# A perceiver layer on eight cores: the fourth context tile of the next part is split one step earlier

**Trace summary.** How to read it: one execution, slowest core, us unless ns; L and a number is a source line. 1 busy time by engine, 2 the same in 40 slices (tenths; PEclk the granted TensorE clock), 3 DMA queues, 4 the chain that set the end, 5 groups by cost and what they waited for, 6 DMA issues and landing times. The chain is left out here.

```text
span 885.9 us, 14746 instructions; the slowest of 8 cores (877.1 to 885.9 us)
## 1 busy us (share of the span) xinstructions
PE 845.6 (95%) x4926; PEld 671.0 (76%) x4926; DVE 622.8 (70%) x1456; ACT 492.0 (56%) x1016; POOL 413.4 (47%) x446
## 2 busy tenths in 40 slices
PE   7878999999999999999999999999999999999997
PEld 6656777777787777777877777778777778777785
DVE  5675678888557788885577888865779787752443
ACT  3454177877342788773427887734277667631411
POOL 2346217777446277774462777734604432310012
PEclk9999999999999999999999999999999999999999
DMA  8614222223201223232012232320122331220720
GB/s 242 210 60 154 73 71 65 98 78 98 95 24 54 78 68 94 78 99 93 25 53 79 66 95 78 101 91 25 54 66 90 90 112 59 62 104 1 237 98 7
DMA packets 42203, 75.83 MB, mean 86 GB/s; under 512 B 4560, under 2 KB 16848, under 8 KB 41104
## 3 DMA queue, kind: packets, MB, share of 16 engines
q1 hardware_dynamic: 42128, 74.89, 27.5%
HBM read 64.26 MB, written 10.62 MB: 85 GB/s over the span
## 5 line engine op out<-in xcount | busy, mean ns | idle before, releaser
L998 DVE TENSOR_TENSOR x_pT_lo<-x_ps_pT,x_pT_hi 128x512 fp32r<-128x512 f32 x256 | 176.2, 688 | 78.1 <-ACT x_pT_hi L820 72.8
L820 ACT CAST x_pT_hi<-x_ps_pT 128x512 fp32r<-128x512 f32 x256 | 150.0, 586 | 114.4 <-PE x_ps_oT L655 104.0
L630 PE MATMUL x_ps_s<-x_kT_hi,x_q 128*128 128x512 f32 x496 | 207.3, 422 | 1.0 <-DVE x_max_new L982 0.6
L643 PE MATMUL x_ps_pT<-all_ident,all_p 128*128 128x128 f32 x1024 | 155.0, 274 | 5.4 <-DVE x_pT_lo L998 5.0
L643 PEld LDWEIGHTS x_ps_pT<-all_ident,all_p 128*128 128x128 f32 x1024 | 124.7, 140 | 45.2 <-DVE x_pT_lo L998 13.2
L805 ACT ACTIVATE all_p<-all_p,x_max_new 128x1024 f32<-128x1024 f32 x128 | 147.6, 1154 | 11.2 <-DVE x_max_new L982 11.2
L655 PE MATMUL x_ps_oT<-x_pT_hi,x_v_hi 128*128 128x512 f32 x256 | 121.7, 475 | 0.0
L630 PEld LDWEIGHTS x_ps_s<-x_kT_hi,x_q 128*128 128x128 f32 x496 | 93.8, 189 | 23.2 <-DVE x_max_new L982 3.4
L1173 POOL TENSOR_TENSOR x_tdelta<-x_tscale,x_tabs 128x512 bf16<-128x512 bf16 x48 | 58.0, 1208 | 96.2 <-DVE x_tscale L1004 95.6
L655 PE MATMUL x_ps_oT<-x_pT_lo,x_v_hi 128*128 128x512 f32 x256 | 101.2, 395 | 0.0
L982 DVE CUSTOM_DVE_ANT_0 all_p<-x_ps_s,all_mask,x_max_mid 128x512 f32<-128x512 f32 x120 | 88.8, 742 | 17.5 <-PE x_ps_s L630 17.5
(11 more groups left out here) (228 smaller groups left out, 1659.9 us busy)
## 6 DMA issues: line engine op xcount, KB each, us to landing
x_q<-q_dram SPq DMA_DIRECT2D x30, 512.0 KB, 4.4
all_tw<-in_ffn_w SPq DMA_DIRECT2D x48, 256.0 KB, 3.0
x_c_in<-in_context SPq DMA_DIRECT2D x32, 256.0 KB, 3.0
ternary_dram<-x_tr SPq DMA_DIRECT2D x48, 128.0 KB, 3.0
all_p<-in_Wq SPq DMA_DIRECT2D x4, 1024.0 KB, 13.8
q_dram<-x_q SPq DMA_DIRECT2D x8, 512.0 KB, 2.9
all_mask<-in_mask SPq DMA_DIRECT2D x8, 512.0 KB, 6.3
x_c_in<-in_Wo SPq DMA_DIRECT2D x8, 512.0 KB, 3.7
```

The lines of the kernel that those rows point to most:

```text
L630: last = nc.tensor.matmul(s_banks[score_bank(rank)][:, :], q[:, unit % 2, a, r * P:(r + 1) * P], b[:, u // QT, c * BANK:(c + 1) * BANK], s ...
L643: last = nc.tensor.transpose(ps_pT[n % 2][:, r * P:(r + 1) * P], p[:, u % 2, r, e * P:(e + 1) * P], ident[:, :])
L820: nc.scalar.copy(pT_hi[:, n % 2, :], ps_pT[n % 2][:, :]).then_inc(pT_hi_done, 1)
L998: nc.vector.tensor_tensor(pT_lo[:, n % 2, :], ps_pT[n % 2][:, :], f32(pT_hi[:, n % 2, :]), ALU.subtract).then_inc(pT_lo_done, 1)
```

**Starting point.**

| | before |
|---|---|
| time, median of three runs | 887.62 us |
| time of the profiled execution | 887.71 us |
| its span on the slowest core, core 6 | 885.9 us |
| span of the other cores | 877.1 to 883.4 us |
| TensorE matmul busy | 845.6 us, 95% |
| VectorE busy | 622.8 us, 70% |
| ScalarE busy | 492.0 us, 56% |
| GpSimd busy | 413.4 us, 47% |
| granted TensorE clock, core 6 | 0.991 |

**Reference program.**

```python
q = (hidden_states @ Wq + bq).reshape(b, s, NH, HD).transpose(0, 2, 1, 3)
k = (encoder_hidden_states @ Wk + bk).reshape(b, se, NKV, HD).transpose(0, 2, 1, 3)
v = (encoder_hidden_states @ Wv + bv).reshape(b, se, NKV, HD).transpose(0, 2, 1, 3)
k = jnp.repeat(k, GROUPS, axis=1)
v = jnp.repeat(v, GROUPS, axis=1)
q = _rmsnorm(q, qn_w)
k = _rmsnorm(k, kn_w)
scores = jnp.einsum('bhsd,bhed->bhse', q, k) * scale + attention_mask[:, None, :, :]
probs = jax.nn.softmax(scores.astype(jnp.float32), axis=-1).astype(q.dtype)
out = jnp.einsum('bhse,bhed->bhsd', probs, v)
```

```python
x = x + cross_attention(layernorm(x), context, mask)
x = x + differential_attention(layernorm(x))
x = x + ternary_ffn(layernorm(x))
```

**Change tried.** In the table `early`, C3 (the split of the fourth context tile of the next part) is moved from step 56 to the end of step 55. In step 56 it stood between R0 (bringing out the first value tile) and X1 (turning the second key tile). It now stands behind V0 (the value projection of the first tile) and ahead of step 56's T, W and H and of R0. It happens at the three boundaries between parts. ScalarE, VectorE and the load queue walk the list in this order; TensorE has no work for C, so the order of its own work is the same.

```diff
-    early = {47: "C0", 48: "C1", 49: "C2", 50: "K0", 52: "K1", 54: "X0 K2", 55: "V0", 56: "R0 C3 X1", 57: "K3",
+    early = {47: "C0", 48: "C1", 49: "C2", 50: "K0", 52: "K1", 54: "X0 K2", 55: "V0 C3", 56: "R0 X1", 57: "K3",
              58: "V1 C4 X2", 60: "V2 C5", 61: "X3 K4"}
```

**Effect.** New time over old: 0.9957, so close to no change.

The changed kernel takes 883.80 us (median of five runs) beside 888.19 us for the kernel before in the same comparison. The ratio is 0.9957, with a 95% interval of 0.9944 to 0.9970: 3.8 us less, between 2.7 and 5.0 us. One of the five runs took 977.01 us, with the cores of one die at a lower granted clock (0.81 to 0.84); the ratios leave such runs out on both sides, so the us worked out from a ratio here can differ by some tenths from the difference of two medians. The profiled execution took 883.24 us.

What follows compares the result with a forecast made beforehand. TensorE, busy 95% of the span, was taken to bound the kernel where the change acts. 887.6 minus 3 times 1.17 is 884.1 us, said as 884.3 for a little coming back; range 883.4 to 886.2.

Steps and rivals of the forecast that it cites:

- the three waits were at the three boundaries, 1.17 us each: Fourth tile's key projection waits for the low half once per part boundary; 3.5 us in three waits, one seen 1.17 us.
- the split fits into idle time of ScalarE and VectorE: After the first value tile: ScalarE's 0.64 us cast, then VectorE's 0.69 us subtraction, done near 592.6, before its job at 593.02.
- The forecast spare time of some 1.2 us: At the key projection: low half there at 592.6, TensorE ends issuing the weighted sum near 593.8, some 1.2 us to spare.
- ScalarE's new wait for the value projection holds nothing up: Nothing ScalarE is made to skip is due meanwhile; TensorE releases the next cast of transposed probabilities only at 592.40.
- the earlier loads and the earlier tiles of step 56 bring nothing: Context loads only start earlier; step 56's later casts and subtractions move up half a microsecond, which nothing on the path needs.
- the 881 us of a sum: Rival in the experiments, no chance given: earlier split brings something besides the wait, so both edits' gains add up to 881 us.
- each boundary is worth 1.17 us: At each of three part boundaries the key projection no longer waits: about 1.17 us less, 3 times 1.17 in all.
- a little comes back at the next part's first scores: At the next part's first scores a little may come back: 884.1 us becomes 884.3.
- The strongest way to no change: VectorE's subtractions or next part's first scores and exponentials give everything back, time stays 887.6 us; within 0.2%: chance 0.11.

Runs made afterwards that it cites:

- both: Kernel before, with the fourth tile's split moved to step 55 and its key projection moved to the end of step 58: 883.41 us, ratio 0.9953.

**Why the prediction was right: one wait, three times, carried to the end.**

**The main cause.** At each of the three boundaries between parts, TensorE stood still between the weighted sum of step 57 and the key projection of the fourth tile, because the low half of that tile wasn't out. Splitting the tile one step earlier took the distance between the two from 1.57 to 0.23 us. All edits of the list, side by side; the time is the median of the slowest core (the change was measured in a series of its own, beside 888.19 us for the kernel before), and the fourth column is TensorE's time on core 6 from the last matmul of step 57's weighted sum to the first of the second value projection, with the same TensorE work in it in every kernel:

| what stands where | time, us | wait for the low half that the profile shows, us, 3 boundaries | that stretch, us | less than before, times 3 | steadier stretch less by, us (median of 8 cores) |
|---|---|---|---|---|---|
| before | 888.03 | 3.5 | 5.58 | 0 | 0 |
| split in step 55 (the change) | 883.80 | 0 | 4.17 | 4.2 | 4.25 |
| split ahead of the value tile in step 56 | 885.38 | 2.2 | 5.16 | 1.3 | 1.35 |
| split behind the key tile in step 56 | 888.76 | 5.3 | 6.19 | -1.8 | -1.8 |
| key projection a step later, split as before | 884.34 | 0 | 4.45 | 3.4 | 3.45 |
| both | 883.41 | 0 | 4.27 | 3.9 | 4.0 |

The steadier stretch is a core's time from its first to its last copy of an output tile of parts 0 to 2, some 473 us with all three boundaries in it. The fourth column is the same within 0.02 us at all three boundaries and on all eight cores of each kernel. The last two columns agree within 0.1 us in every row: what TensorE loses or gains at a boundary reaches the end of the third one in full.

**That the three waits were at the three boundaries, 1.17 us each: right.** They are gone on the changed kernel, and moving the split by half a microsecond either way within step 56 moved them all to 2.2 and 5.3 us.

**That the split fits into idle time of ScalarE and VectorE: right.** ScalarE's cast began at 586.26 us, 0.09 us after the value projection, and VectorE's subtraction ended at 587.60, before its next job at 588.02. The forecast spare time of some 1.2 us came out as 1.12 us (the key projection starts at 588.72).

**That ScalarE's new wait for the value projection holds nothing up: right.** The next cast of probabilities still started when TensorE released it, with 0.52 us of idle time ahead of it.

**That the earlier loads and the earlier tiles of step 56 bring nothing: right.** With the split left in place, its loads with it, and only the key projection put a step later, the kernel took 884.34 us, and both edits together took 883.41 us, not the 881 us of a sum. With the split put behind the key tile, that tile came out as early as in the changed kernel, and the steadier stretch grew by 1.8 us.

**That each boundary is worth 1.17 us: undersized.** It was worth 1.41 us. The prediction took the idle time of the wait's row. That row counts from the end that the record gives to the matmul before, and a matmul is recorded 0.39 us long although the next starts 0.23 us behind it. From start to start the distance fell by 1.57 less 0.23, 1.34 us; the projection itself, from its first matmul to the next transpose, fell from 2.87 (595.06 to 597.93) to 2.80 us (588.72 to 591.52), as the second matmul of the projection started 0.31 us behind the first where the first had waited, and 0.23 us where it had not. Together 1.41 us, three times that 4.2 us, and not 3.5. The rows behind these sums, core 6 of the kernel before and then of the changed kernel:

```profile
595.37 0.39 PE L556 MATMUL x_ps_k<-x_w_lo,x_cT_hi 128*128 128x512 f32 x1
...
597.93 0.60 PE L643 MATMUL x_ps_pT<-all_ident,all_p 128*128 128x128 f32 x4
...
599.07 0.39 PE L556 MATMUL x_ps_v<-x_w_hi,x_cT_hi 128*128 128x512 f32 x1
```

```profile
588.95 0.39 PE L556 MATMUL x_ps_k<-x_w_lo,x_cT_hi 128*128 128x512 f32 x1
...
591.52 0.60 PE L643 MATMUL x_ps_pT<-all_ident,all_p 128*128 128x128 f32 x4
...
592.66 0.40 PE L556 MATMUL x_ps_v<-x_w_hi,x_cT_hi 128*128 128x512 f32 x1
```

The Trainium skill, TensorE: Matmul & The Clock Gate, in its step-by-step part on what happens when a matmul is issued, says that the drain of one matmul overlaps the fill of the next; the 0.39 us shown beside 0.23 us from start to start agree with that.

**That a little comes back at the next part's first scores: not seen.** The steadier stretch holds two such places and the waits at all three boundaries, and it fell by all of the 4.2 us. The two misses, 0.7 us too little and 0.2 us given back that wasn't, point the same way: 3.3 us less was forecast, and the ratio gives 3.8. The 4.2 us of the traces lie within its interval of 2.7 to 5.0 us.

**The strongest way to no change, that VectorE or the first scores of the next part take it all back: did not happen**, as the 4.25 us by which the steadier stretch fell and the 3.8 us of the whole time show.

**What to carry to other kernels.**

Where one engine is the chain, as TensorE is here, a wait in it is worth its full length as far as the chain goes (4.2 us at the three waits, 4.25 us over the whole steadier stretch), and two things removed it: what it waits for made sooner in a neighbour's idle time, or other ready work put ahead of it. Put the producer right behind its own last release, if what comes next in that queue is due later than the producer takes. Size a matmul's wait from start to start against the ordinary spacing, here 1.41 us where the idle time read 1.17 us. A short wait can stand in no row at all: with the projection put a step later, 0.18 us of it was left at each boundary and the profile showed none.

**What the runs showed of the hardware.**

**A subtraction on VectorE with both operands in SBUF was held up by a GpSimd product that was under way.** It is the context split, L932. Alone it took 0.69 us in the changed kernel's step 55, and 0.85 us with the split ahead of the value tile in step 56, where a GpSimd product was under way from 586.13 to 587.17 us: it ended 0.55 us behind GpSimd (586.87 plus 0.85 is 587.72). Two such products and the next tile's split, on core 6 of the changed kernel:

```profile
587.89 1.04 POOL L1133 TENSOR_TENSOR x_kn<-x_kb,x_rs 128x512 f32<-128x512 f32 x1 [2.71 <-PE x_ps_turn L611]
...
596.22 1.04 POOL L1133 TENSOR_TENSOR x_kn<-x_kb,x_rs 128x512 f32<-128x512 f32 x1 [1.59 <-PE x_ps_turn L611]
...
596.90 0.91 DVE L932 TENSOR_TENSOR x_cT_lo<-x_c_in,x_cT_hi 128x512 fp32r<-128x512 f32 x1
```

The second product ends at 597.26, and the subtraction again 0.55 us behind it, at 597.81. Of the 32 context splits of that core 11 took more than 0.7 us, up to 1.44 us, and each of them ended 0.54 to 0.56 us behind a GpSimd instruction. The subtraction of the probabilities, which reads PSUM and SBUF, kept its 0.69 us at 588.02 while the first of the two products ran from 587.89 to 588.93. The Trainium skill, SBUF — State Buffer, section SBUF: two separate sides, says that VectorE with two SBUF inputs and a GpSimd operation that reads SBUF share a port pair as an exclusive lock, so that whichever starts second is blocked for the other's whole instruction. The equal 0.55 us behind GpSimd's end agree with it; the second operand was not moved elsewhere to test it. One case differs: a GpSimd power of 128x4 elements ran from 56.70 to 57.71 us, and a context split that began at 57.40, in its midst, took its plain 0.69 us.

```profile
56.70 1.01 POOL L1118 TENSOR_TENSOR x_qrs<-x_qvar,all_neghalf 128x4 f32<-128x4 f32 x1
...
57.40 0.69 DVE L932 TENSOR_TENSOR x_cT_lo<-x_c_in,x_cT_hi 128x512 fp32r<-128x512 f32 x1
```

So, as the profile records them, not every GpSimd instruction held the subtraction for its whole length.

**The cores differ by their context loads.** On cores 3, 4 and 6 of the changed kernel the steadier stretch was 1.3 to 1.9 us longer than on the other five, whose figures lie between 468.3 and 468.6 us. ScalarE's waits from 136 to 612 us for the loads of context tiles were 5.6, 6.2 and 6.1 us there. These are cores 0 and 3:

```profile
ACT x_cT_hi L784 <- DMA x_c_in<-in_context: 2.7, 3, 0.9
```

```profile
ACT x_cT_hi L784 <- DMA x_c_in<-in_context: 5.6, 3, 2.8
```

Core 1, with waits of 4.1 us of which none was over 1.5 us, lost nothing (468.5 us), so it is the single long waits of 2.6 us and more that go with the longer stretches. Core 3 was the slowest core of that execution, so part of the metric hangs on loads that the change doesn't touch. That the late load costs TensorE this much is read from the traces and wasn't tried by itself.
